# Attention scores with 64 contraction rows for each head of a pair, in place of 128 rows half filled with zeros

## The chip, the cores and the metric

The kernel runs on one core of one Trainium2 chip. The metric is device time in microseconds (us) for one execution of the whole program, lower is better. Before the change it is 3289.18 us, the median of 3 runs (3287.25 to 3290.65).

## The reference

The program is two layers over 4 sequences of 1024 tokens, 256 features: a state-space block, a mixture of experts, an attention block and a second mixture of experts, all in float32. Only the attention block is touched:

```python
EMBED_DIM, NUM_HEADS, HEAD_DIM, SCALE = 256, 16, 16, 256 ** -0.5
q = (x @ wq + bq).reshape(b, t, h, hd).transpose(0, 2, 1, 3)
k = (x @ wk + bk).reshape(b, t, h, hd).transpose(0, 2, 1, 3)
v = (x @ wv + bv).reshape(b, t, h, hd).transpose(0, 2, 1, 3)
scores = jnp.einsum('bhqd,bhkd->bhqk', q, k) * SCALE
probs = jax.nn.softmax(scores, axis=-1)
attn = jnp.einsum('bhqk,bhkd->bhqd', probs, v)
attn = attn.transpose(0, 2, 1, 3).reshape(b, t, d)
return attn @ wo + bo
```

Its input and its output are layer-normalised and added to the residual stream. There are 16 heads of 16 features, 1024 queries and 1024 keys in each of 4 batches.

## The kernel before, in words

`attention_stage` loops over 4 batches. Each engine has its program of a batch; they meet at semaphores.

**Operands.** A head's 16 query features are cut into a high and a low part in float32r, and so are the keys; with a row for a shift they fill up to 49 rows of a half of 64 partitions (HALF). Two heads, a pair, share the 128 partitions of QS[:, c, :]: head 2c in partitions 0 to 63, head 2c+1 in 64 to 127. KS has an entry for each head: KS[:, 2c, :] holds the keys of head 2c in the lower half and zeros in the upper, KS[:, 2c+1, :] the other way round. So a matmul over all 128 rows of QS and of one head's KS gives this head's scores. The zeros are written once ahead of the loop, by a memset on GpSimd (L1785) and one on VectorE (L1825). QS and KS are filled by "stacks": two matmuls with constant matrices (L2100, L2102) into a bank, which VectorE or ScalarE copies out (Q: L1905, L2033; K: L1902, L2029). A K stack holds two heads and is copied out by two instructions of 64 partitions each.

**Maxima (M).** The softmax takes the exact row maximum off. For a quad of 4 heads there are 64 units (4 heads, 8 query tiles of 128, 2 halves of 512 keys): a matmul (L2142) into one of NM = 3 banks MRING, and on VectorE a reduction to its maximum (L1940). `shifts` then takes the maxima (L1948), turns them with small matmuls (L2152) into rows of queries and adds them to QS (L1954).

**Scores (S).** For each quad there are 16 steps (2 groups of 512 queries, 8 key tiles of 128). A step has four score matmuls (L2209), one for each head, into NR = 4 banks RING, shared with the stacks and the projections; ScalarE takes the exponential of each (L2055). Then come the value matmuls of the step before (L2165): four heads, each with 17 columns, to the four column places of the bank PO; the trace has two records for each.

**Order on TensorE.** The batch opens with transposes and the projections for Q, K and V (L2114, L2125, L2131) and the stacks of the first 512 tokens; then the 64 maxima units of quad 0, with a late stack after every fourth; then quads 0 to 3. While quads 0 to 2 run, the maxima of the quad behind them are computed ahead: in their first 14 steps four or five units a step, put between the four score matmuls. At step 14 of a quad stand the shift matmuls. After the second step of each half-quad stand four transposes of outputs (L2175), which VectorE normalises; the last half of quad 3 has output projections too (L2183, L2191).

`put` and `mput` wait until the bank's last reader is through: for the n-th maxima unit, the reading of unit n - 3.

## Time and profile before

| | |
|---|---|
| profiled execution, first to last instruction | 3288.3 us |
| median of the timed runs | 3289.18 us |
| mean granted TensorE clock | 0.909 of full speed |
| TensorE busy with matmuls | 2745.1 us (83%) |
| VectorE busy | 1615.4 us (49%) |
| ScalarE busy | 1161.8 us (35%) |
| GpSimd busy | 652.4 us (20%) |
| attention stage, within the span | about 1356 to 2600 us |

PE is TensorE with its matmuls, PEld its weight loads, DVE is VectorE, ACT ScalarE, POOL GpSimd. The busy shares are means over four stages with different limits; the attention stage is four nearly equal batches of about 308 us. Matmuls are pipelined: a matmul of 512 columns is shown with about 0.40 us though the next one starts 0.23 us after it, so starts have to be read, not busy time.

### The profile page before, as it was taken

How to read it: one execution, taken by the hardware profiler on the slowest of the kernel's cores; microseconds unless marked ns; L12 is line 12 of the kernel's file. 1: busy time of each engine (PE TensorE's matmuls, PEld its weight loads, DVE VectorE, ACT ScalarE, POOL GpSimd, SP SyncE). 2: the span in 40 equal slices, each digit the busy share in tenths (PEclk: the TensorE clock that was granted, in tenths of full speed). 3: DMA queues.
4: the chain of work that ended last, by engine and by line, in shares of the span. 5: the costliest groups of instructions: out<-in, count | busy, mean ns of one | idle time of the engine just before them, and what ended most of it. 6: DMA issues, size and time to landing. Idle time of an engine off the chain costs nothing. (4 is left out here: it accounts for less than half of the span.)

```text
span 3288.3 us, 44133 instructions
## 1 busy us (share of the span) xinstructions
PE 2745.1 (83%) x12336; PEld 1721.4 (52%) x12361; DVE 1615.4 (49%) x3515; ACT 1161.8 (35%) x2314; POOL 652.4 (20%) x867
## 2 busy tenths in 40 slices
PE   6999999999688993289979997998899721999990
PEld 3677766677545773145444544554455421666660
DVE  3443333443622335788648846884787430222226
ACT  2333333233221122146744673565366400111112
POOL 1233322333271332200000000001000134111112
PEclk9999999999599997589999999999999755999995
DMA  8930000000221224100000000000000312111114
GB/s 212 164 7 0 0 0 0 0 0 0 69 96 32 89 88 144 30 1 1 1 1 1 1 1 2 1 1 2 1 1 1 125 67 81 47 45 45 45 46 156
DMA packets 117390, 131.89 MB, mean 40 GB/s; under 512 B 33960, under 2 KB 103304, under 8 KB 117000
## 3 DMA queue, kind: packets, MB, share of 16 engines
q1 hardware_dynamic: 104200, 94.53, 12.4%
q0 software_dynamic: 13056, 35.73, 3.1%
q8 instruction: 65, 1.06, 0.1%
q14 instruction: 69, 0.57, 0.1%
HBM read 69.34 MB, written 60.96 MB: 40 GB/s over the span
## 5 line engine op out<-in xcount | busy, mean ns | idle before, releaser
L1940 DVE TENSOR_REDUCE at_M<-at_MRING 128x1 f32<-128x512 f32 x1024 | 629.0, 680 | 97.3 <-PE at_MRING L2142 97.3
L2142 PE MATMUL at_MRING<-at_KS,at_QS 128*128 128x512 f32 x1024 | 440.4, 435 | 21.8 <-ACT at_KS L2029 6.2
L2209 PE MATMUL at_RING<-at_QS,at_KS 128*128 128x512 f32 x1024 | 398.7, 428 | 4.1 <-DVE at_QS L1954 3.4
L2055 ACT ACTIVATE at_PB<-at_RING 128x512 f32<-128x512 f32 x512 | 265.6, 603 | 178.7 <-PE at_RING L2209 176.9
L2209 PEld LDWEIGHTS at_RING<-at_QS,at_KS 128*128 128x128 f32 x1024 | 188.6, 191 | 219.5 <-issue 74.7
L2142 PEld LDWEIGHTS at_MRING<-at_KS,at_QS 128*128 128x128 f32 x1024 | 196.9, 193 | 160.6 <-DVE at_M L1940 123.9
L1338 DVE TENSOR_TENSOR ex_HH<-ex_SG,ex_PUP 128x176 f32<-128x176 f32 (+1 forms) x146 | 74.8, 512 | 363.5 <-PE ex_PUP L1365 363.5
L1315 ACT ACTIVATE ex_SG<-ex_PGA 128x176 f32<-128x176 f32 (+1 forms) x146 | 66.7, 457 | 526.3 <-PE ex_PGA L1365 526.3
L1365 PE MATMUL ex_PGA<-moe_WU,ex_XT 128*128 x584 | 203.0, 471 | 18.2 <-issue 10.2
L1405 PE MATMUL ex_PY<-moe_WD,ex_HT 128*128 (+1 forms) x864 | 210.4, 380 | 0.0
L1365 PE MATMUL ex_PUP<-moe_WU,ex_XT 128*128 x584 | 194.7, 456 | 0.0
L2055 ACT ACTIVATE at_H<-at_RING 128x512 f32<-128x512 f32 x256 | 139.7, 599 | 114.6 <-PE at_RING L2209 114.1
L1405 PEld LDWEIGHTS ex_PY<-moe_WD,ex_HT 128*128 128x128 f32 (+1 forms) x864 | 152.6, 190 | 15.0
L1792 POOL TENSOR_TENSOR at_VE<-at_MVX,at_EPSC 128x4 f32<-128x4 f32 x8 | 1.6, 200 | 776.6 <-DVE at_MVX L1841 776.6
L1303 POOL DMA_INDIRECT expert_rows<-ex_YO,ex_XG x144 | 141.7, 984 | 68.8 <-issue 68.8
L1359 PE MATMUL ex_PX<-ex_IDENT,ex_XG 128*128 128x128 f32 x296 | 57.1, 275 | 108.1 <-DMA ex_XG<-routed_rows 108.1
L1365 PEld LDWEIGHTS ex_PGA<-moe_WU,ex_XT 128*128 128x128 f32 x584 | 99.2, 191 | 87.7 <-issue 84.3
L2055 ACT ACTIVATE at_HT<-at_RING 128x512 f32<-128x512 f32 x256 | 141.0, 618 | 0.0
L1234 POOL DMA_INDIRECT routed_rows<-moe_XN,dp_POS x128 | 123.6, 966 | 81.2 <-DVE dp_POS L1168 42.4
L2165 PE MATMUL at_PO<-at_PB,at_VS 128*17 128x512 f32 x1024 | 134.8, 598 | 0.0
L2165 PE MATMUL at_PO<-at_H,at_VS 128*17 128x512 f32 x512 | 133.1, 598 | 0.0
L2165 PE MATMUL at_PO<-at_HT,at_VS 128*17 128x512 f32 x512 | 133.1, 598 | 0.0
(277 smaller groups left out, 4647.1 us busy)
## 6 DMA issues: line engine op xcount, KB each, us to landing
ex_XG<-routed_rows SPq DMA_DIRECT2D x160, 128.5 KB, 2.1
routed_rows<-mb_EMPTY SPq DMA_DIRECT2D x80, 256.0 KB, 9.2
cb_GY<-expert_rows SPq DMA_DIRECT2D x32, 512.0 KB, 5.1
moe_WU<-in_up SPq DMA_DIRECT2D x8, 1024.0 KB
X<-in_x SPq DMA_DIRECT2D x8, 512.0 KB, 3.5
moe_WD<-in_down SPq DMA_DIRECT2D x8, 512.0 KB
out<-X SPq DMA_DIRECT2D x8, 512.0 KB, 2.6
moe_WU<-in_up SPq DMA_DIRECT2D x8, 352.0 KB
```

The lines of the kernel that those rows point to most:

```text
L1234: g.indirect_dma_start(out=xs, out_offset=bass.IndirectOffsetOnAxis(ap=POS[:, n, t:t + 1], axis=0), in_=XN[:, t // GT, t % GT, :], in_offs ...
L1303: g.indirect_dma_start(out=ys, out_offset=bass.IndirectOffsetOnAxis(ap=XG[n][:, D:ROW].bitcast(U32), axis=0), in_=YO[n][:, :], in_offset=N ...
L1315: nc.scalar.activation(SG[m][:, :], PGA[m][:, 0:hid], ACT.Silu).then_inc(sg_ready, 1)
L1338: nc.vector.tensor_tensor(HH[m][:, :], SG[m][:, :], PUP[m][:, 0:hid], ALU.mult).then_inc(hh_ready, 1)
L1359: ins = nc.tensor.transpose(PX[:, k * P:(k + 1) * P], XG[n][:, k * P:(k + 1) * P], IDENT[:, :])
L1365: ins = nc.tensor.matmul(bank[m][:, 0:hid], XT[m][:, k, :], WU[:, e, k, at:at + hid], start=(k == 0), stop=(k == KD - 1))
L1405: ins = nc.tensor.matmul(PY[n % 2][:, 0:D], HT[n % 2][0:HP, c, :], WD[0:HP, here, c, :], start=(c == 0), stop=(c == HC - 1))
L1940: V.tensor_reduce(M2[:, j, qt, half:half + 1], bank[:, :], AX.X, ALU.max).then_inc(m_read, 1)
L2055: nc.scalar.activation(PB[(step * 4 + j) % PBUF], bank[:, :], ACT.Exp).then_inc(r_act, 1)
L2142: T.matmul(mput()[:, :], QS[:, c, qt * P:(qt + 1) * P], KS[:, quad * 4 + j, half * GROUP:(half + 1) * GROUP], start=True, stop=True).then_ ...
L2165: ins = T.matmul(PO[32 * j:32 * j + VW, :], VS[:, kt, head * VW:(head + 1) * VW], PB[(step * 4 + j) % PBUF], start=(kt == 0), stop=(kt == ...
L2209: T.matmul(put(("S", quad, g, kt, j))[:, :], KS[:, quad * 4 + j, kt * P:(kt + 1) * P], QS[:, c, g * GROUP:(g + 1) * GROUP], start=True, st ...
```

## The change

The two heads of a pair now share one entry of KS, as they do of QS, with no zeros. Each score and each maxima matmul takes only the 64 partitions of its head. The maxima units of a pair's heads alternate, and in a step both heads' scores stand next to each other, ahead of the maxima units. The two memsets go, and a K stack is copied out by one instruction.

```diff
-        KS = sb("KS", [P, AH_HEADS, SEQ], F32R)
+        KS = sb("KS", [P, PAIRED, SEQ], F32R)
...
+        def max_unit(n):
+
+            pair, rest = divmod(n, 2 * AT * HALVES)
+            return 2 * pair + rest % 2, rest // 2 // HALVES, rest // 2 % HALVES
...
-            nc.gpsimd.memset(KS[HALF[1], 0::2, :].bitcast(F32), 0.0).then_inc(k_zero, 1)
-            g.wait_ge(k_zero, 1)
...
-            V.memset(KS[HALF[0], 1::2, :].bitcast(F32), 0.0).then_inc(prep, 1)
...
-                            for h, rows in enumerate(HALF):
-                                ins = V.tensor_scalar(KS[rows, 2 * c + h, cols], bank[rows, :],
-                                                      ONE_ROW[rows, 0:1], None, ALU.add)
+                            ins = V.tensor_scalar(KS[:, c, cols], bank[:, :], ONE_ROW[:, 0:1],
+                                                  None, ALU.add)
...
-                            for h, rows in enumerate(HALF):
-                                ins = nc.scalar.activation(
-                                    KS[rows, 2 * c + h, cols], bank[rows, :], ACT.Identity,
-                                    bias=ONE_ROW[rows, 0:1])
+                            ins = nc.scalar.activation(KS[:, c, cols], bank[:, :],
+                                                       ACT.Identity, bias=ONE_ROW[:, 0:1])
...
                 def maxima(quad, n):
-                    j, qt, half = n // (AT * HALVES), n // HALVES % AT, n % HALVES
-                    c = quad * 2 + j // 2
-                    T.matmul(mput()[:, :], QS[:, c, qt * P:(qt + 1) * P],
-                             KS[:, quad * 4 + j, half * GROUP:(half + 1) * GROUP], start=True,
+                    j, qt, half = max_unit(n)
+                    c, rows = quad * 2 + j // 2, HALF[j % 2]
+                    T.matmul(mput()[:, :], QS[rows, c, qt * P:(qt + 1) * P],
+                             KS[rows, c, half * GROUP:(half + 1) * GROUP], start=True,
                              stop=True).then_inc(m_full, 1)
...
-                        for j in range(4):
-                            c = quad * 2 + j // 2
-                            T.matmul(put(("S", quad, g, kt, j))[:, :],
-                                     KS[:, quad * 4 + j, kt * P:(kt + 1) * P],
-                                     QS[:, c, g * GROUP:(g + 1) * GROUP], start=True,
-                                     stop=True).then_inc(r_full, 1)
+                        for pair in range(2):
+                            c = quad * 2 + pair
+                            for j, rows in enumerate(HALF):
+                                T.matmul(put(("S", quad, g, kt, 2 * pair + j))[:, :],
+                                         KS[rows, c, kt * P:(kt + 1) * P],
+                                         QS[rows, c, g * GROUP:(g + 1) * GROUP], start=True,
+                                         stop=True).then_inc(r_full, 1)
                             if quad < QUADS - 1:
                                 units = ahead(step)
-                                for n in units[len(units) * j // 4:len(units) * (j + 1) // 4]:
+                                for n in units[len(units) * pair // 2:
+                                               len(units) * (pair + 1) // 2]:
                                     maxima(quad + 1, n)
```

The waits on the semaphores `k_zero` and `prep` ahead of the loops are made to fit. VectorE's `maxima` uses `max_unit` too.

## Rows read from the trace of the kernel before

**Rows 1.** The page's costliest groups of instructions, VectorE's first.
```profile
L1940 DVE TENSOR_REDUCE at_M<-at_MRING 128x1 f32<-128x512 f32 x1024 | 629.0, 680 | 97.3 <-PE at_MRING L2142 97.3
```

**Rows 2.** Stretches of batch 0: length, then busy us by engine, clock, DMA.
```profile
1448.20:1458.00 9.80, 8.25 (x17) 2.90 (x15) 9.80 (x17) 1.36 (x2) 0.00 (x0) 0.93 0.00 1
...
1463.00:1467.00 4.00, 4.00 (x10) 3.16 (x11) 2.28 (x4) 2.40 (x4) 0.00 (x0) 0.51 0.00 0
...
1516.40:1569.70 53.30, 53.10 (x285) 27.30 (x281) 43.60 (x76) 34.06 (x68) 0.00 (x0) 1.00 0.00 1
```

**Rows 3.** Timeline of two steps of quad 1 (start us, us, engine).
```profile
1526.46 0.50 PE L2209 MATMUL at_RING<-at_QS,at_KS 128*128 128x512 f32 x1
1526.57 0.19 PEld L2142 LDWEIGHTS at_MRING<-at_KS,at_QS 128*128 128x128 f32 x1
1526.80 0.39 PE L2142 MATMUL at_MRING<-at_KS,at_QS 128*128 128x512 f32 x1
...
1527.22 3.08 DVE L1940 TENSOR_REDUCE at_M<-at_MRING 128x1 f32<-128x512 f32 x5 [0.44 <-PE at_MRING L2142]
...
1528.18 0.88 PE L2142 MATMUL at_MRING<-at_KS,at_QS 128*128 128x512 f32 x2
1528.57 0.19 PEld L2142 LDWEIGHTS at_MRING<-at_KS,at_QS 128*128 128x128 f32 x1 [0.41 <-DVE at_M L1940]
...
1528.99 1.05 PE L2165 MATMUL at_PO<-at_PB,at_VS 128*17 128x512 f32 x8
...
1529.98 0.50 PE L2209 MATMUL at_RING<-at_QS,at_KS 128*128 128x512 f32 x1
...
1531.70 0.40 PE L2142 MATMUL at_MRING<-at_KS,at_QS 128*128 128x512 f32 x1
...
1533.01 0.50 PE L2209 MATMUL at_RING<-at_QS,at_KS 128*128 128x512 f32 x1
```

**Rows 4.** Timeline of the last two steps of quad 0, TensorE.
```profile
1510.54 1.20 PE L2209 MATMUL at_RING<-at_QS,at_KS 128*128 128x512 f32 x4
...
1511.57 1.82 PE L2152 MATMUL at_MRING<-at_IDENTR,at_MP 128*97 128x128 f32 x16
...
1514.30 1.21 PE L2209 MATMUL at_RING<-at_QS,at_KS 128*128 128x512 f32 x4
...
1515.44 1.05 PE L2165 MATMUL at_PO<-at_PB,at_VS 128*17 128x512 f32 x8
```

**Rows 5.** Timeline of the K stacks of batch 0 and of the first maxima.
```profile
1396.06 0.40 PE L2100 MATMUL at_RING<-at_HI,at_STACK 128*128 128x512 f32 x1
...
1397.19 8.39 ACT L2029 ACTIVATE at_KS<-at_RING,at_ONE_ROW 64x512 fp32r<-64x512 f32 x12 [0.34 <-PE at_RING L2102]
...
1401.43 0.50 PE L2100 MATMUL at_RING<-at_HI,at_STACK 128*128 128x512 f32 x1 [0.67 <-ACT at_KS L2029]
...
1402.00 3.60 PE L2125 MATMUL at_RING<-at_HT,at_WQ 128*128 128x512 f32 x8
...
1417.58 1.38 ACT L2029 ACTIVATE at_KS<-at_RING,at_ONE_ROW 64x512 fp32r<-64x512 f32 x2 [1.33 <-PE at_RING L2102]
...
1419.09 0.79 PE L2142 MATMUL at_MRING<-at_KS,at_QS 128*128 128x512 f32 x1 [1.55 <-ACT at_KS L2029]
```

**Rows 6.** Timeline of VectorE at the start of quad 0.
```profile
1464.24 0.69 DVE L1940 TENSOR_REDUCE at_M<-at_MRING 128x1 f32<-128x512 f32 x1 [1.39 <-PE at_MRING L2142]
...
1466.80 0.69 DVE L1940 TENSOR_REDUCE at_M<-at_MRING 128x1 f32<-128x512 f32 x1 [0.16 <-PE at_MRING L2142]
```

**Rows 7.** Timeline of quad 3 of batch 0, TensorE and ScalarE.
```profile
1630.00 1.20 PE L2209 MATMUL at_RING<-at_QS,at_KS 128*128 128x512 f32 x4
...
1632.11 1.21 PE L2209 MATMUL at_RING<-at_QS,at_KS 128*128 128x512 f32 x4
...
1632.65 2.06 ACT L2055 ACTIVATE at_PB<-at_RING 128x512 f32<-128x512 f32 x4
```

**Rows 8.** Timeline of VectorE in the attention stage's preparation.
```profile
1367.87 1.23 DVE L1827 CAST at_STACK<-at_VS 128x2048 fp32r<-128x2048 f32 x1 [1.08 <-DMA at_VS<-in_stack]
```

## What I predicted, before the changed kernel was run

> **What bounds the kernel now.** Only the attention stage is touched, so I read that stage batch by batch: first the costliest groups of instructions, then a table of stretches for one batch, then the timeline of single steps, since only there can be seen which wait ends last. The costliest group is VectorE's reduction of a bank to row maxima, 1024 of 680 ns, idle 97.3 us for the maxima matmuls [rows 1]. In the table, a quad that works a quad ahead (1516.4 to 1569.7) takes 53.3 us, with TensorE busy 53.1 and VectorE 43.6 [rows 2]. By that row TensorE looks like the bound, and a change that runs its matmuls two at a time would be worth a lot. The timeline says otherwise [rows 3]. One step is four score matmuls (S) and four or five maxima matmuls (M) in turn, then eight records of value matmuls, about 1.0 us. In the step from 1526.46 to 1529.98 (3.52 us, five M), the first M starts 0.34 us after the first S, its reduction 0.42 later. The five reductions take 3.08 us, so (3.08 - 0.68)/4 = 0.60 us each. There are three M banks: the fifth M may not start before the second reduction is over, at 1527.22 + 0.60 + 0.68 = 1528.50. Its weight load waits for exactly this (1528.57), the matmul starts at 1528.66 (two in 0.88 us, each 0.40), the value matmuls 0.33 later, at 1528.99. So a five-M step is already set by VectorE from its first M on: 0.34 + 0.42 + 1.28 + 0.16 + 0.33 + 0.99 = 3.52. Faster matmuls between do nothing for it; only the place of the first M, the value matmuls and the hand-over count. A four-M step (1529.98 to 1533.01, 3.03 us) is set by TensorE: its fourth M starts 1.72 us after the first S; seven pitches of 0.23 us plus the first's 0.1 give that. By VectorE alone it could start at 0.34 + 0.42 + 0.68 + 0.16 = 1.60.
>
> **What the change does, part by part.** I take one of four equal batches and multiply by 4. The unknown is whether two matmuls with 64 contraction rows each, in different halves of the array, run side by side. No matmul of this trace has such a shape. The nearest row is the value matmuls: four of them, 17 columns each, go to four column places and eight records end 1.05 us after the first starts, though one lasts 598 ns, so matmuls in separate parts of the array do overlap [rows 3]. From below, a pair costs two pitches, 0.47 us (no overlap); from above, one pitch, 0.235. I take one pitch, since the overlapping row is the nearest.
>
> Steps with maxima ahead: the order within a step becomes S S M M S S M M (M). With overlap the first M stays at 0.34, so the eight five-M steps of a quad gain nothing and the six four-M steps gain 1.72 - 1.60 = 0.12 each. About one in six starts behind the normalising of the previous outputs on VectorE, so five: 0.6 us a quad, times 3 = 1.8. Bounds: without overlap the first M is 0.235 later, which costs about 7 x 0.235 + 5 x 0.12 = 2.2 us a quad, 6.7 a batch; above, no more than 2.2.
>
> Last two steps of such a quad (no maxima): the four S from 1510.54 are followed at 1511.57 by the shift matmuls, which also wait for VectorE, so I take nothing there. The four S from 1514.30 lead to value matmuls at 1515.44; two pairs in place of four save 2 x 0.235 = 0.47 [rows 4]. Times 3 = 1.4 (bounds 0 and 1.9).
>
> Writes of KS: a K stack is read out by one 128-partition instruction in place of two of 64. On ScalarE twelve halves take 8.39 us, 0.70 each [rows 5]; six whole ones take about 4.2. This readout holds back TensorE: the eight K stacks start at 1396.06 and the next projection at 1402.00, 5.94 us, where sixteen matmuls at 0.235 are 3.76. The readers then keep up (the eighth stack needs the fourth's bank at 1399.35; ScalarE is through with it at 1397.19 + 3 x 0.70 = 1399.29). Gain 5.94 - 3.76 = 2.2 (bounds 1.0, if a whole one costs more than a half, and 2.4). Before the first M, ScalarE's pair of halves (1417.58, 1.38 us) ends just ahead of the first M at 1419.09; one instruction saves 0.7 (0.6 to 0.8) [rows 5]. The late K stacks lie under the maxima and are free.
>
> First maxima of a batch: 64 units at 0.60 us, VectorE full; other order and shape cost nothing while it is. Between four M, two 128-row stack matmuls run, and so the array changes form twice a round. The hand-over from a full matmul to value matmuls took 0.33 against a pitch of 0.23 [rows 3], so 0.1 each; six pitches of 0.235 leave 1.0 us of a 2.4 us round, which covers this. Uncovered it would be 12 x 0.2 = 2.4 us a batch. The Trainium skill (TensorEngine Tiling (Array Packing), Key Properties) says that a change of tiling mode drains TensorE; this trace agrees in kind by the 0.1 us just read, and the sum would not differ while VectorE covers it.
>
> Start of quad 0: the clock is at 1.2 GHz (granted 0.51) [rows 2]. VectorE gets its first four reductions only every (1466.80 - 1464.24)/3 = 0.85 us [rows 6]; with pairs it runs at 0.60, so 3 x 0.25 = 0.8 gained (0 to 1.2).
>
> Last quad: no maxima. A step is 2.11 us on TensorE (1630.00 to 1632.11) while ScalarE's four exponentials take 2.06 with the last one's tail, (2.06 - 0.60)/3 = 0.49 apart, or 1.95 a step [rows 7]. The second engine is right behind, and the fourth S waits for its reading: a fourth S, the hand-over and the value matmuls and the next S's result (0.16 + 0.33 + 0.98 + 0.54) make 2.01; I take 2.03. So 12 steps x 0.08 = 1.0 (bounds 0 and 1.9). The steps with projections behind them wait for VectorE's reads; nothing.
>
> Preparation: both 6.9 us memsets go, but VectorE's next instruction waits 1.08 us for the DMA of the stack constants after them [rows 8]: nothing. Were that DMA not there, up to 6.9 once.
>
> Sum a batch: 1.8 + 1.4 + 2.2 + 0.7 + 0.8 + 1.0 = 7.9; four batches 31.6 us. Span 3288.26 - 31.6 = 3256.7, and the runs' median lies 0.92 above that span: **3257 us**, -1.0%.
>
> **The rivals.** *No overlap*, so that the new form does not do what it is for. The value matmuls speak against it; that they differ in columns, not rows, speaks for it. Ahead steps lose 6.7 and the last steps gain nothing, KS writes still give 2.9, and the last quad and its like 0: +3.8 a batch, +15, **3304 us**. This is the rival on the other side; it decides once a pair takes more than about 0.4 us.
>
> *Weights loaded late.* If a half's next weights can't load while that half still runs, a pair costs a load and a matmul: a load's start lies 0.11 us after the one before it at the step's head and 0.23 ahead of its matmul [rows 3], so about 0.11 + 0.22 = 0.33, and the first M comes 0.1 later. Then ahead steps lose 7 x 0.1 = 0.7 a quad and gain nothing in four-M steps (-2.1 a batch), the quad's last step gives 0.8, KS writes 2.9, the two small ones 1.5 together: 3.1 a batch, -12, **3277 us**. Against it: the load at 1526.57 begins inside the S matmul of 1526.46, for the same rows [rows 3]. The Trainium skill (TensorE: Matmul & The Clock Gate, What overlaps and what doesn't) says that a weight load overlaps running matmuls only where the row group differs, which speaks against this change; the load just named does not agree for whole-array matmuls, and no run here shows halves.
>
> *The clock.* After a stretch in which TensorE only did one M per 0.60 us the granted clock went from 2.4 to 1.2 GHz (0.93 over 1448.2 to 1458, then 0.51), and it stayed at 2.4 in the dense quads (1.00) [rows 2]. The change makes TensorE's work in those quads half as much array. Should the clock fall there, the 1.65 us of each step that are TensorE's (0.34 + 0.33 + 0.98) double: 1.65 x 42 steps, with about 1.2 x 16 for the last quad and 6 for the quads' ends, is 94 a batch, +377, less 32: up to **3634 us**; at half the time about 3445. It wipes out the gain if low for a twelfth of these quads. Against it: every step still has pairs and value matmuls all through, without the long idle stretches of the first maxima, and with the same number of instructions.
>
> *More than expected:* if the hand-over to the value matmuls (0.33) shrinks to a bare pitch, 0.1 less in each of 48 steps of a batch, -19 more: **3238 us**.
>
> **How the numbers follow.** Forecast 0.60, late weights 0.11, no overlap 0.13, clock 0.09, more than expected 0.07. A difference under 0.2% (6.6 us) can't be told from none here. The forecast's own range is 3248 (all upper bounds: 2.2 + 1.9 + 2.4 + 0.8 + 1.2 + 1.9 = 10.4 a batch, -42) to 3272. For 8 in 10 I go from 3238 to 3306, which leaves out the clock and some tails. Faster: 0.60 + 0.07 and most of late weights, 0.75; same 0.05, out of late weights and a half-way case; slower 0.20.
>
> **What would show it.** Pairs of S and of M that start within some 20 ns of each other; four S from first to value matmuls in about 0.67 us in a quad's last step; five-M steps still at 3.5 us and four-M steps at 2.9; VectorE's idle time ahead of the first reduction of a step unchanged at 0.44; KS writes of 128 partitions, half in number, and the second projection 2.2 us earlier in a batch; a granted clock of 1.00 in quads 1 and 2. Wrong I'd be if the first M of a step moved (every 0.1 us is 0.1 x 42 x 4 = 17 us), or if the clock fell.

## The result, and the profile after

| | before | after |
|---|---|---|
| median of the timed runs | 3289.06 us (3287.25 to 3290.65) | 3306.62 us (3302.75 to 3310.49) |
| ratio, 95% interval | | 1.0054 (1.004 to 1.0068) |
| profiled span, granted clock | 3288.3 us, 0.909 | 3308.7 us, 0.881 |

The change makes the kernel slower by 0.5%. I had forecast 3257 us, with a range from 3238 to 3306. The page of the kernel after shows VectorE's idle time ahead of the reductions at 136.1 us where [rows 1] have 97.3:

```profile
L1940 DVE TENSOR_REDUCE at_M<-at_MRING 128x1 f32<-128x512 f32 x1024 | 631.5, 682 | 136.1 <-PE at_MRING L2139 136.1
```

To see where that lies I cut each batch at landmarks of VectorE: its first copy of HT, the first reduction of quad 0's maxima, and the first instruction of `shifts` for each of the four quads; the fourth batch ends with its last normalised output. `shifts` of the next quad begins at step 14, so the last step of quads 0 to 2 lies in the stretch behind it, and the forecast is divided in the same way. Sums over the four batches, in us:

| stretch | before | after | difference | predicted |
|---|---|---|---|---|
| start of a batch to the first reduction | 174.9 | 163.2 | -11.7 | -11.6 |
| first maxima (64 units) to the first shift | 154.0 | 199.4 | **+45.5** | 0 |
| quad 0, to the shift for quad 1 | 209.6 | 212.5 | +2.9 | -5.6 |
| quads 1 and 2, to the shift for quad 3 | 426.0 | 417.9 | -8.1 | -8.6 |
| from the last shift to the next batch | 259.1 | 251.0 | -8.1 | -5.9 |
| sum | 1223.5 | 1244.1 | +20.6 | -31.6 |

Without the second line the change would have gained 25 us. The stretches of batch 0 of the kernel after (columns as in [rows 2]: TensorE's matmuls, its weight loads, VectorE, ScalarE, GpSimd, granted clock, DMA): first maxima, quad 0, quad 1:

```profile
1413.80:1463.90 50.10, 44.66 (x86) 18.85 (x85) 39.45 (x64) 7.70 (x12) 0.00 (x0) 0.52 0.00 1
1463.90:1516.40 52.50, 47.09 (x246) 20.74 (x248) 43.11 (x74) 29.51 (x57) 0.00 (x0) 0.87 0.00 1
1516.40:1568.70 52.30, 47.72 (x284) 18.86 (x280) 43.70 (x77) 33.92 (x66) 0.00 (x0) 1.00 0.01 1
```

The same stretch of first maxima before took 38.8 us at a clock of 0.94:

```profile
1419.90:1458.70 38.80, 34.28 (x87) 15.83 (x86) 38.44 (x64) 11.77 (x18) 0.00 (x0) 0.94 0.00 1
```

VectorE's busy time there is nearly the same (38.4 and 39.5 us for the same 64 reductions); what is new is that it stands idle for 10.7 us in place of 0.4, and a clock of 0.52, which is the 1.2 GHz level. In quad 1 the clock is 1.00 as before and a quad takes 1.0 us less.

The timeline of one round (four maxima units and one stack) after, at 1.2 GHz:

```profile
1420.51 0.79 PE L2139 MATMUL at_MRING<-at_KS,at_QS 64*128 64x512 f32 x1 [0.36 <-DVE at_M L1940]
1421.23 0.29 PEld L2097 LDWEIGHTS at_RING<-at_HI,at_STACK 128*128 128x128 f32 x1 [0.44 <-issue]
1421.23 0.79 PE L2097 MATMUL at_RING<-at_HI,at_STACK 128*128 128x512 f32 x1
1421.82 0.63 PE L2099 MATMUL at_RING<-at_LO,at_STACK 128*128 128x512 f32 x1
1422.38 1.22 PE L2139 MATMUL at_MRING<-at_KS,at_QS 64*128 64x512 f32 x3
1423.21 1.29 DVE L1940 TENSOR_REDUCE at_M<-at_MRING 128x1 f32<-128x512 f32 x2 [0.96 <-PE at_MRING L2139]
1423.96 0.79 PE L2139 MATMUL at_MRING<-at_KS,at_QS 64*128 64x512 f32 x1 [0.36 <-DVE at_M L1940]
```

From fourth maximum to fourth maximum it is a chain: 0.72 us to the stack matmul (the array changes form), 0.59 to the stack's second, 0.56 to the next three maxima (form again), 0.83 until the first of them can be reduced, 0.75 until that bank takes the next fourth maximum: 3.45 us, where four reductions at 0.60 take 2.4. A round is 1.05 us too long: 0.96 of it is VectorE's idle time, the rest is that the reduction behind it takes 0.68 us and not 0.60. This happens eleven times in batch 0, which makes 11.5 us; the stretch is longer by 50.1 - 38.8 = 11.3. The first round of batch 1 still ran at 2.4 GHz (the clock fell at 1729.9):

```profile
1726.35 4.87 DVE L1940 TENSOR_REDUCE at_M<-at_MRING 128x1 f32<-128x512 f32 x8 [1.06 <-PE at_MRING L2139]
1727.10 0.49 PE L2139 MATMUL at_MRING<-at_KS,at_QS 64*128 64x512 f32 x1 [0.55 <-DVE at_M L1940]
1727.52 0.50 PE L2097 MATMUL at_RING<-at_HI,at_STACK 128*128 128x512 f32 x1
1727.85 0.40 PE L2099 MATMUL at_RING<-at_LO,at_STACK 128*128 128x512 f32 x1
1728.18 1.80 PE L2139 MATMUL at_MRING<-at_KS,at_QS 64*128 64x512 f32 x4
```

Here the same hand-overs are 0.42, 0.33 and 0.33 us, and VectorE runs eight reductions without a gap: the cover that I had counted on is there at this clock. And the kernel before began the first maxima of batch 0 at 1.2 GHz (up to 1422.5), so its first round shows the whole-array form at that clock. The weight load of its fourth maximum, which starts together with it, comes first:

```profile
1420.66 0.29 PEld L2142 LDWEIGHTS at_MRING<-at_KS,at_QS 128*128 128x128 f32 x1 [0.65 <-DVE at_M L1940]
1421.26 0.63 PE L2100 MATMUL at_RING<-at_HI,at_STACK 128*128 128x512 f32 x1
1421.68 0.63 PE L2102 MATMUL at_RING<-at_LO,at_STACK 128*128 128x512 f32 x1
1422.11 1.06 PE L2142 MATMUL at_MRING<-at_KS,at_QS 128*128 128x512 f32 x3
1422.74 1.88 DVE L1940 TENSOR_REDUCE at_M<-at_MRING 128x1 f32<-128x512 f32 x3 [0.34 <-PE at_MRING L2142]
```

The same three hand-overs are 0.60, 0.42 and 0.43 us in place of 0.72, 0.59 and 0.56, and the idle time is 0.34 against 0.96 after. In a version below whose first maxima have 128 rows again (with the copy KZ), the fourth batch has two such whole-array rounds in a row at 1.2 GHz, with 0.37 and 0.38 us idle. So of the 0.96 a round, a little under 0.4 goes with the clock alone, and the rest, about 0.6, with the changes of form at that clock.

### The profile page after: what moved, and what is told of

Read it like the earlier page. It is cut to its first block and busy times, and to the rows that moved or that the text cites. A ratio compares the mean times of both kernels' runs of the same rounds, so it can differ in the third digit from the quotient of the medians.

```text
span 3308.7 us, 44066 instructions
## 1 busy us (share of the span) xinstructions
PE 2718.4 (82%) x12336; PEld 1621.3 (49%) x12361; DVE 1602.3 (48%) x3502; ACT 1121.1 (34%) x2262; POOL 645.5 (20%) x866
## 3 DMA queue, kind: packets, MB, share of 16 engines
q8 instruction: 66, 1.08, 0.1%
## 5 line engine op out<-in xcount | busy, mean ns | idle before, releaser
L1940 DVE TENSOR_REDUCE at_M<-at_MRING 128x1 f32<-128x512 f32 x1024 | 631.5, 682 | 136.1 <-PE at_MRING L2139 136.1
L2139 PE MATMUL at_MRING<-at_KS,at_QS 64*128 64x512 f32 x1024 | 402.9, 519 | 71.8 <-DVE at_M L1940 58.4
L2139 PEld LDWEIGHTS at_MRING<-at_KS,at_QS 64*128 64x128 f32 x1024 | 171.5, 215 | 265.0 <-DVE at_M L1940 251.1
L2207 PE MATMUL at_RING<-at_QS,at_KS 64*128 64x512 f32 x1024 | 268.6, 470 | 4.3 <-DVE at_QS L1954 3.4
L2207 PEld LDWEIGHTS at_RING<-at_QS,at_KS 64*128 64x128 f32 x1024 | 113.4, 190 | 231.0 <-issue 85.5
```

The source lines that it names most:

```text
L1940: V.tensor_reduce(M2[:, j, qt, half:half + 1], bank[:, :], AX.X, ALU.max).then_inc(m_read, 1)
L2139: T.matmul(mput()[:, :], QS[rows, c, qt * P:(qt + 1) * P], KS[rows, c, half * GROUP:(half + 1) * GROUP], start=True, stop=True).then_inc(m ...
L2207: T.matmul(put(("S", quad, g, kt, 2 * pair + j))[:, :], KS[rows, c, kt * P:(kt + 1) * P], QS[rows, c, g * GROUP:(g + 1) * GROUP], start=Tr ...
```

## The experiments

Each ratio below is to the kernel before, run beside it (medians 3289.1 to 3290.8 us). Two theories. **Height:** with 64-row maxima between the stacks the granted clock of the first maxima falls to 1.2 GHz, where it stays at 2.4 with 128 rows, zeros or not; the low clock and the changes of form together leave VectorE waiting. **Rival:** the clock is incidental, and what costs is the change's other work in this stretch: the alternation of forms alone, the unit order, or the writes of KS.

**One part alone, in the kernel before.** KS keeps its zeros, its writes and the old order; only quad 0's maxima matmuls take their head's 64 rows.

```diff
-                    T.matmul(mput()[:, :], QS[:, c, qt * P:(qt + 1) * P],
-                             KS[:, quad * 4 + j, half * GROUP:(half + 1) * GROUP], start=True,
+                    rows = slice(0, P) if quad else HALF[j % 2]
+                    T.matmul(mput()[:, :], QS[rows, c, qt * P:(qt + 1) * P],
+                             KS[rows, quad * 4 + j, half * GROUP:(half + 1) * GROUP],
+                             start=True,
```

> The kernel before, with one edit: the maxima matmuls of the first quad of each batch take only the 64 partitions of their head (QS and KS), in the old order; all else has 128 rows. Clock theory (half-height matmuls at one per 0.60 us let the granted clock stay at 1.2 GHz, and there each change between 64-row and 128-row matmuls is no longer covered by VectorE): from first maximum to shift a batch takes 49 to 50 us in place of 38.4, granted clock about 0.5 in it, total 3289 + 4 x 11 = 3330 to 3340. Rival (the loss comes from the order in pairs, or from something in the steps): this stretch stays at 38.4, total 3289.

Measured: 3334.99 us (3332.15 to 3339.45), ratio 1.0138 (1.0121 to 1.0155). The first maxima take 50.0 us in the first three batches and 51.1 in the fourth; each other line of the table is as before or up to 2.3 us shorter over the four batches. Its stretch and one of its rounds, in the timeline:

```profile
1417.50:1467.50 50.00, 48.69 (x88) 22.42 (x86) 39.34 (x64) 11.77 (x18) 0.00 (x0) 0.53 0.00 1
```

```profile
1431.77 0.79 PE L2100 MATMUL at_RING<-at_HI,at_STACK 128*128 128x512 f32 x1
1432.92 2.37 PE L2143 MATMUL at_MRING<-at_KS,at_QS 64*128 64x512 f32 x4
1433.75 2.48 DVE L1940 TENSOR_REDUCE at_M<-at_MRING 128x1 f32<-128x512 f32 x4 [0.96 <-PE at_MRING L2143]
```

So neither the order of units nor the writes are needed for the loss: 64 rows in place of 128 in these 256 matmuls alone cost 47 us over the four stretches (44 between the medians), and the idle time of a round is again 0.96.

**That part undone, in the kernel after.** A zero-filled copy KZ of the first two pairs' keys serves quad 0's maxima over 128 rows; it costs two more writes of 64 partitions for each stack of these pairs.

```diff
+        KZ = sb("KZ", [P, 4, SEQ], F32R)
...
+                            for h, rows in enumerate(HALF if c < 2 else ()):
+                                ins = V.tensor_scalar(KZ[rows, 2 * c + h, cols], bank[rows, :],
+                                                      ONE_ROW[rows, 0:1], None, ALU.add)
...
+                    if quad:
+                        q, k = QS[rows, c, :], KS[rows, c, :]
+                    else:
+                        q, k = QS[:, c, :], KZ[:, j, :]
```

ScalarE's copies get the same two writes, and GpSimd writes the zeros of KZ once ahead of the loop.

> The changed kernel, but the maxima matmuls of the first quad take 128 rows again, from a copy of four heads' keys with zeros in the other half (KZ); this costs two more 64-partition writes for the first two K stacks, about 1.4 us a batch ahead of the first maximum. Clock theory: the first maxima are back at 38.4 us a batch and a clock of 1, quad 0 takes 51 to 52, the other gains stay: 5 to 6 us a batch below the kernel before, 3265 to 3270. Rival (the change of array form as such costs, in the steps too, whatever the clock): still 3290 or more.

Measured: 3272.19 us (3269.44 to 3274.65), ratio 0.994 (0.9923 to 0.9956). Its first maxima in the table of stretches:

```profile
1418.90:1457.70 38.80, 34.57 (x87) 16.34 (x85) 38.42 (x64) 7.72 (x12) 0.00 (x0) 0.90 0.00 1
```

The first maxima are back at 38.7 to 39.3 us and the clock at 0.85 to 0.90, while quads 1 and 2 keep their gain (52.2 us each). The extra writes take the preparation back to 43.6 to 44.1 us a batch, 3.0 more than after where I expected 1.4, and so the total is just above the expected range.

**More work at the same height.** Each maxima matmul of quad 0 is issued twice into its bank, so the result is the same and TensorE is busier.

```diff
+                    bank = mput()
+                    for again in range(1 if quad else 2):
+                        ins = T.matmul(bank[:, :], QS[rows, c, qt * P:(qt + 1) * P],
+                                       KS[rows, c, half * GROUP:(half + 1) * GROUP],
+                                       start=True, stop=True)
+                    ins.then_inc(m_full, 1)
```

> The changed kernel, but each maxima matmul of the first quad is issued twice into its bank (same result), so TensorE does twice the 64-row work there. If more matmul work alone lifts the clock: granted clock near 1 in the first maxima, 39 to 42 us there, about 3265 to 3275, although TensorE has more to do. If twice the half-height work is not enough: clock still 0.5, a round of four units then takes about 3.45 + 4 x 0.43 less what VectorE hides, some 4 to 5 us, 55 to 70 us in the stretch, 3330 or more. The rival that alternation as such costs, whatever the clock, gives 50 us or more too, but at a clock near 1.

Measured: median 3306.76 us over ten runs (3289.11 to 3310.68), ratio 1.0034 (1.0016 to 1.0052). Three runs lie at 3289 to 3291 and seven at 3305.6 to 3310.7. The profiled run shows both conditions in one program, batch 0 and batch 3:

```profile
1416.50:1460.90 44.40, 39.46 (x148) 19.71 (x146) 39.81 (x65) 7.71 (x12) 0.00 (x0) 0.92 0.00 1
2336.20:2397.70 61.50, 60.32 (x148) 31.93 (x146) 41.06 (x66) 7.70 (x12) 0.00 (x0) 0.52 0.00 1
```

With twice the matmuls the stretch is *shorter* than after's where the clock stays at 2.4 GHz (44.4 against 50.1), and 17 us longer than that where it falls. At 2.4 GHz the doubled 64-row matmuls with their changes of form cost 6 us, where the single ones cost 11 at 1.2; the low clock is a necessary part of that loss. Batches 0 to 2 had 0.92 and batch 3 had 0.52. The same instructions ran at either level in one program, so this experiment gives both prices, but no certain way to keep the clock, and neither expectation came true as a whole.

**The alternation taken away.** All twelve late stacks go ahead of the first maximum; the maxima stay at 64 rows.

```diff
-                for n in range(4 * AT * HALVES):
-                    maxima(0, n)
-                    if n % 4 == 3 and n // 4 < len(later):
-                        stack(later[n // 4][0])
+                for name, _ in later:
+                    stack(name)
+                for n in range(4 * AT * HALVES):
+                    maxima(0, n)
```

> The changed kernel, but the twelve late stacks of a batch run ahead of the first maxima, not between them: no change of array form in that stretch. They cost 7 to 8 us there. Clock theory with uncovered changes of form: the clock is still at 1.2 GHz, but a maximum every 0.60 us fits (a matmul takes 0.43), so 38.4 us in the stretch, total 3 us a batch below the changed kernel, about 3295. If half-speed matmuls alone make the stretch long, without the alternation: it stays near 50, total 3335.

Measured: 3288.15 us (3286.07 to 3290.32), ratio 0.9992 (0.9982 to 1.0002). Its first maxima in the table of stretches, and VectorE's timeline inside:

```profile
1421.40:1459.80 38.40, 36.51 (x64) 16.93 (x61) 38.35 (x64) 1.00 (x2) 0.00 (x0) 0.54 0.00 1
```

```profile
1431.62 9.05 DVE L1940 TENSOR_REDUCE at_M<-at_MRING 128x1 f32<-128x512 f32 x15
```

The clock is down (0.54), and VectorE has no gap all the same: one 64-row matmul per reduction is quick enough at 1.2 GHz. The low clock alone costs nothing here; it costs with the stacks between. This run does not say what brings the clock down: it fell 4.0 to 4.7 us after the start of the last stack matmul, but with 128-row maxima alone (before, and with KZ) it fell as well, 3.8 to 9.9 us after it. And every kernel with 64-row maxima between the stacks changes form twice a round. So it is shown that going to 64 rows in this stretch brings the clock down, but not whether the 64 rows do it or the changes of form that come with them: no run has the one without the other between the stacks. What the stacks cost ahead of the maxima (45.7 to 46.4 us to the first reduction, against 39.9 to 41.5) eats half of what this wins.

**The writes of KS apart.** The kernel after, with each K stack copied out in two instructions of 64 partitions, as before.

```diff
-                            ins = nc.scalar.activation(KS[:, c, cols], bank[:, :],
-                                                       ACT.Identity, bias=ONE_ROW[:, 0:1])
+                            for rows in HALF:
+                                ins = nc.scalar.activation(KS[rows, c, cols], bank[rows, :],
+                                                           ACT.Identity,
+                                                           bias=ONE_ROW[rows, 0:1])
```

VectorE's copies are divided in the same way.

> The changed kernel, but a K stack is copied out by two instructions of 64 partitions again. By my sum this takes 2.2 us (eight K stacks) and 0.7 us (ahead of the first maximum) a batch: projections to first maximum 2.9 us longer, total 3307 + 11.6 = 3318. Rival (TensorE or VectorE set that stretch, the wider writes gave nothing): 3307.

Measured: 3323.56 us (3321.08 to 3325.18), ratio 1.0101 (1.0086 to 1.0117). The time from a batch's start to the first reduction is 45.08, 42.87, 43.03 and 43.46 us, 11.2 more in all than after; the whole copies were predicted to be worth 11.6. The spans of the two kernels differ by 13.1 us: these 11.2, 2.7 more in the first maxima, and less than 1 elsewhere.

**The old order.** The kernel after with 64 rows, but the units in the old order (all of a head's, then the next head's) and a step's scores and maxima in turn.

```diff
-                    j, qt, half = max_unit(n)
+                    j, qt, half = n // (AT * HALVES), n // HALVES % AT, n % HALVES
...
+                                if quad < QUADS - 1:
+                                    units = ahead(step)
+                                    at = 2 * pair + j
+                                    for n in units[len(units) * at // 4:
+                                                   len(units) * (at + 1) // 4]:
+                                        maxima(quad + 1, n)
```

> The changed kernel with 64 rows, but with the order of before: maxima units head by head, and in a step one score matmul and then its share of maxima. If the gain in quads 1 and 2 (1.03 us each) comes from pairs side by side: steps of four maxima are back near 3.0 us, only the quad's last step keeps its 0.47, so 52.7 to 53.2 us a quad, total 3308 to 3314. If 64 rows alone, in any order, give it (a score and a maxima matmul of different halves overlap too): 52.2 as in the changed kernel, 3307. The first maxima stay at 50 us by the clock theory in both.

Measured: 3293.61 us (3289.93 to 3296.93), ratio 1.001 (1.0001 to 1.002). The first maxima still take 49.7 to 50.1 us, so the unit order has no part in that loss. But quads 1 and 2 take 51.0 us each, less than before (53.3) and after (52.2), which neither theory had. Two steps that follow each other, VectorE's lines and the start of the second step on TensorE, say how:

```profile
1583.58 3.08 DVE L1940 TENSOR_REDUCE at_M<-at_MRING 128x1 f32<-128x512 f32 x5 [0.44 <-PE at_MRING L2139]
1586.90 2.48 DVE L1940 TENSOR_REDUCE at_M<-at_MRING 128x1 f32<-128x512 f32 x4 [0.24 <-PE at_MRING L2139]
```

```profile
1586.34 0.50 PE L2207 MATMUL at_RING<-at_QS,at_KS 64*128 64x512 f32 x1
1586.34 0.50 PE L2139 MATMUL at_MRING<-at_KS,at_QS 64*128 64x512 f32 x1
```

Where the first maximum belongs to the *other* half than the first score, both start at 1586.34, and VectorE waits 0.24 us in place of 0.44. (The timeline names no halves; which half a matmul has follows from the kernel's order.) With the old units this happens for a part of the steps only.

**The end of the extra writes' cost.** KZ as above, and TensorE waits for the last of quad 0's K stacks only ahead of the 33rd unit, which is the first that reads it.

```diff
-                for c in range(2):
-                    wait_read(pe, i, seat[("ST", HALVES - 1, 1, c)][0])
+                wait_read(pe, i, seat[("ST", HALVES - 1, 1, 0)][0])
...
+                    if n == 2 * AT * HALVES:
+                        wait_read(pe, i, seat[("ST", HALVES - 1, 1, 1)][0])
                     maxima(0, n)
```

> The hybrid (first quad's maxima with 128 rows from the zero-filled copy KZ, all else as in the changed kernel), and TensorE waits for the second pair's keys only before the 33rd maxima unit, which is the first to read them. VectorE's writes for the first pair end about 0.7 us before ScalarE's for the second. If that wait stands on the path: projections to first maximum 0.5 to 0.8 us shorter a batch, total 3272 - 3 = 3269. If VectorE's writes end last anyway: no change.

Measured: 3269.48 us (3267.59 to 3275.27), ratio 0.9943 (0.9929 to 0.9956). The preparation is 42.2 to 43.8 us in place of 43.6 to 44.1; against the version without the late wait that is inside the spread of the runs. Its quad 0 takes 50.87, 52.51, 50.86 and 53.27 us, and this spread tells something about quad 0 (below).

**Whom a score is paired with.** Two kernels on this base with scores and maxima strictly in turn; a table picks, for every place of a step, a maximum of the other half than the score ahead of it, or of the same half. Nothing else differs; `first` stands here for the number in the kernels, 1 for the other half and 0 for the same.

```diff
+        for step in range(AHEAD_STEPS):
+            for at in range(len(ahead(step))):
+                side = (at + first) % 2
+                if at == 4:
+                    side, extra = extra, 1 - extra
+                head = len(max_units) // (2 * AT * HALVES) * 2 + side
+                done = sum(u[0] == head for u in max_units)
+                max_units.append((head, done // HALVES, done % HALVES))
```

Same half:

> The same kernel as the crossed one, with the one difference that the maxima matmul behind each score matmul uses the same half of the array. Theory of the first maximum: it can't start beside the score, 0.34 as before, so 52.2 us a quad and 3269 in all. If the interleaving as such helps, whatever the halves: as the crossed one.

Other half:

> The hybrid with the late wait, but in the steps every score matmul is followed at once by a maxima matmul of the other half of the array (score low half, maximum high half, score high, maximum low, and so on), by a table of units made for it. Theory: what counts in a step is how late its first maximum starts; side by side with the first score it starts 0.11 us after it in place of 0.34, so every one of 14 steps a quad is 0.23 shorter: 52.2 - 3.2 = 49.0 us a quad, less where VectorE normalises: 49.0 to 49.6; total 3269 - 4 x 3 x 3 = 3231 to 3240. If it is the interleaving as such that helped in the run with the old order (51.0): 51.0, total 3255.

Measured: same half 3276.21 us (3266.65 to 3280.62), ratio 0.9959 (0.9943 to 0.9975), quads 1 and 2 at 52.2 us; other half **3244.32 us** (3237.61 to 3246.77), ratio 0.986 (0.9843 to 0.9876), quads 1 and 2 at 49.7 to 49.8. A four-maxima step of each, same half first:

```profile
1536.02 0.51 PE L2235 MATMUL at_RING<-at_QS,at_KS 64*128 64x512 f32 x2
1536.36 0.40 PE L2165 MATMUL at_MRING<-at_KS,at_QS 64*128 64x512 f32 x2
1536.79 2.48 DVE L1958 TENSOR_REDUCE at_M<-at_MRING 128x1 f32<-128x512 f32 x4 [0.43 <-PE at_MRING L2165]
```

```profile
1548.07 0.50 PE L2235 MATMUL at_RING<-at_QS,at_KS 64*128 64x512 f32 x1
1548.08 0.73 PE L2165 MATMUL at_MRING<-at_KS,at_QS 64*128 64x512 f32 x2
1548.64 2.48 DVE L1958 TENSOR_REDUCE at_M<-at_MRING 128x1 f32<-128x512 f32 x4 [0.23 <-PE at_MRING L2165]
```

The first maximum starts 0.34 us behind the first score, or 0.01. Of the 0.33 us, 0.13 is lost again: the first maximum's reduction starts 0.56 us behind it where it was 0.43 (1548.08 to 1548.64, 1536.36 to 1536.79). A quad gains 2.45 us, 0.175 for each of its 14 steps, which is the 0.20 less of VectorE's idle time, less what the rest of a step gives back; I had expected 0.23 a step. The medians of the two lie 32 us apart, but the five runs of the same-half kernel fall into two at 3267 and three at 3276 to 3281 us, which nothing here explains; the two profiled executions, 3265.6 and 3242.8 us, lie 22.8 apart, 19.6 of it in quads 1 and 2 and 5.1 in quad 0. This is the best version: 1.4% faster than before, 1.9% faster than the change as made.

## Why the prediction was wrong

**The step that failed** is the first maxima of a batch: "64 units at 0.60 us, VectorE full; other order and shape cost nothing while it is", with the changes of form at 0.1 us each, covered by 1.0 us of slack a round. I priced that hand-over and the six pitches of 0.235 from rows at 2.4 GHz. At that clock the stretch is still covered (the eight gapless reductions from 1726.35). But the shape itself changed what clock is granted: the stretch went from 0.94 to 0.52, and at 1.2 GHz the round's chain is 3.45 us, longer than VectorE's 2.4. It cost 45.5 us, all of the forecast gain and 14 more. The experiment with 64 rows alone in the kernel before (+47 us), and the one that undoes them in the kernel after (back to 38.7 to 39.3 us), show the cause; the one without alternation shows that the low clock needs the stacks between to do harm. Even the "uncovered" case that I wrote down, 2.4 us a batch, was priced at 2.4 GHz; it was 11.4.

The slack was mis-sized too. I counted TensorE's pitches, but with three banks the round is a chain through VectorE: fourth maximum, two stack matmuls, next maximum, its reduction, the bank's release. As an estimate from rows at 2.4 GHz, before it is 0.81 (1423.48 to 1424.29) + 0.44 + 0.74 = 1.99 us, and after it is 1.08 (1727.10 to 1728.18) + 0.44 + 0.74 = 2.26, where 0.44 and 0.74 are read in a step of quad 1 (1535.23 to 1535.67 to 1536.41). So the slack was 0.4 us a round and not 1.0, and the changes of form left 0.14 of it.

**The rival about the clock** was right in kind and wrong in place. I put it in the dense quads, where the clock stayed at 1.00, and argued from the work that TensorE does *there*. The rows had pointed elsewhere: the clock falls at the end of the first maxima, once the stacks between are over [rows 2]. The clock fell at the end of that stretch already before. I read that row as a property of a bare maxima stretch and did not ask what halving the rows does beside it. Its price, 94 us a batch, was that of the wrong place.

**Overlap of the two halves**, the unknown on which the forecast rested, is real. Pairs start together and the steps came out as worked out. Two steps of quad 1 after, the first with four maxima and the second with five, beside [rows 3]:

```profile
1534.89 0.51 PE L2207 MATMUL at_RING<-at_QS,at_KS 64*128 64x512 f32 x2
1535.00 0.19 PEld L2139 LDWEIGHTS at_MRING<-at_KS,at_QS 64*128 64x128 f32 x2
1535.23 0.40 PE L2139 MATMUL at_MRING<-at_KS,at_QS 64*128 64x512 f32 x2
1535.67 2.48 DVE L1940 TENSOR_REDUCE at_M<-at_MRING 128x1 f32<-128x512 f32 x4 [0.44 <-PE at_MRING L2139]
...
1536.41 0.50 PE L2139 MATMUL at_MRING<-at_KS,at_QS 64*128 64x512 f32 x1 [0.31 <-DVE at_M L1940]
...
1536.84 0.61 PE L2162 MATMUL at_PO<-at_H,at_VS 128*17 128x512 f32 x2
...
1537.82 0.50 PE L2207 MATMUL at_RING<-at_QS,at_KS 64*128 64x512 f32 x2
...
1541.35 0.50 PE L2207 MATMUL at_RING<-at_QS,at_KS 64*128 64x512 f32 x2
```

2.93 us with four maxima (2.9 forecast) and 3.53 with five (3.5); the idle time ahead of the first reduction is unchanged at 0.44. In a quad's last step the scores take 0.66 us to the value matmuls (1519.77 to 1520.43), with 0.67 forecast and 1.14 in [rows 4]:

```profile
1519.77 0.73 PE L2207 MATMUL at_RING<-at_QS,at_KS 64*128 64x512 f32 x4
1520.43 1.05 PE L2162 MATMUL at_PO<-at_PB,at_VS 128*17 128x512 f32 x8
```

Quads 1 and 2 gained 8.1 us of 8.6.

**Weights loaded late** is refuted: the loads for the first two maxima begin at 1535.00, inside the two score matmuls of 1534.89 that hold the same rows. The Trainium skill (TensorE: Matmul & The Clock Gate, What overlaps and what doesn't) lets a load overlap only where the row group differs; the trace of after does not agree for halves either. Where the form changes, however, the load does wait: the stack's at 1421.23 starts together with its matmul, and the weight side of TensorE is idle for 0.44 us ahead of it. The Trainium skill (TensorEngine Tiling (Array Packing), Key Properties) says that a change of tiling mode drains the engine; here the trace agrees that a change costs time. The hand-overs into and out of the stacks are 0.72 and 0.56 us at 1.2 GHz against 0.60 and 0.43 in the same places of the whole-array kernel, and 0.42 and 0.33 at 2.4 GHz against 0.34 and 0.24. The 0.1 us that I had taken for each is right at 2.4 GHz.

**Writes of KS and the start of the first maxima.** The eight K stacks and the copies, beside [rows 5]:

```profile
1393.95 0.40 PE L2097 MATMUL at_RING<-at_HI,at_STACK 128*128 128x512 f32 x1
...
1395.08 3.71 ACT L2028 ACTIVATE at_KS<-at_RING,at_ONE_ROW 128x512 fp32r<-128x512 f32 x6 [0.34 <-PE at_RING L2099]
...
1397.68 1.88 PE L2122 MATMUL at_RING<-at_HT,at_WQ 128*128 128x512 f32 x4
```

3.73 us from the first stack matmul to the projection (3.76 forecast, 5.94 before). This piece is the same in all four batches, and so is the 0.7 ahead of the first maximum (4.40 to 3.70 us from the last stacks to the first reduction, in the three batches where the clock was up before). The stretch gained 11.7 us of 11.6, and splitting the copies again took 11.2 back. By batches, though, it is 5.1, 1.8, 1.8 and 3.0 where I had 2.9 each: the start of a batch moved by up to 1.2 us either way, and before lost 1.1 in batch 0 to the low clock. That these cancel in the sum is luck. The preparation's memsets were worth nothing, as forecast, since the DMA of the stack constants ends last there, only with a longer wait than in [rows 8]:

```profile
1366.89 1.23 DVE L1828 CAST at_STACK<-at_VS 128x2048 fp32r<-128x2048 f32 x1 [8.39 <-DMA at_VS<-in_stack]
```

**Quad 0** was forecast at -1.4 us a batch up to the shift for quad 1 and lost 0.7. The first gain came: nine reductions run without a gap, where [rows 6] have a pitch of 0.85, and the ninth ends 0.8 us sooner after the shift than before, as forecast. But the clock, low at the shift before and after, rises later: 13.4, 18.7, 15.5 and 14.1 us behind it in the four batches, against 8.2 to 9.3 before, and the value matmuls of these steps run at 1.2 GHz. VectorE's timeline after, then the same of the version with KZ and the late wait, whose clock rose 8.2 us behind the shift in batch 0:

```profile
1469.43 5.47 DVE L1940 TENSOR_REDUCE at_M<-at_MRING 128x1 f32<-128x512 f32 x9 [1.38 <-PE at_MRING L2139]
1476.98 2.48 DVE L1940 TENSOR_REDUCE at_M<-at_MRING 128x1 f32<-128x512 f32 x4 [2.08 <-PE at_MRING L2139]
```

```profile
1460.94 5.47 DVE L1948 TENSOR_REDUCE at_M<-at_MRING 128x1 f32<-128x512 f32 x9 [1.38 <-PE at_MRING L2155]
1466.85 2.48 DVE L1948 TENSOR_REDUCE at_M<-at_MRING 128x1 f32<-128x512 f32 x4 [0.43 <-PE at_MRING L2155]
```

The granted clock after, from the start of these reductions to the next group:

```profile
1470.00:1477.00 7.00, 7.00 (x25) 3.38 (x25) 4.92 (x10) 3.69 (x8) 0.00 (x0) 0.50 0.01 2
```

In the other it is 0.50 from 1460 to 1463 and 1.00 from 1464 on. An idle time of 2.08 us against 0.43: that is 1.65 us, and it is what separates quads 0 of 52.5 from those of 50.9. At the same rise of 8.2 us quad 0 takes 52.17 us before and 50.87 with halves, a gain of 1.3, so the forecast part came and the later rise took more than it. The loss does not come from the low clock of the first maxima: with 64 rows in those alone and 128 in quad 0, the clock rose after 7.3 to 10.3 us, as it does before. With 64 rows in quad 0 it rose after 8.1 to 8.3 us in 6 batches of the 36 profiled, and after 11.9 to 18.7 in the others. Why in one batch and not in another stays open.

**The last quad** gave 8.1 us where 5.9 were forecast (the table counts the last step of quad 2 here), and that the two lie so near is luck. Up to its twelfth step it gained 1.0 us a batch where the forecast had 1.5, half of it in the last step of quad 2; plain steps came out as taken (from 1637.22 to 1641.28 two steps, 2.03 each), but those with outputs in them gave nothing. The steps with projections lost 0.35 in three batches. The other 4.2 us come from the clock: from the last value matmuls to the next batch, where the change alters no matmul, the three stretches took 18.0 to 18.3 us in place of 19.5 to 19.8, with a granted clock of 0.83 to 0.87 in place of 0.78 to 0.80. The kernel with 64 rows in the first maxima alone, whose last quad is as before, has 19.4 us at 0.77 twice and 18.0 at 0.88 once; the one with the split copies, whose scores are halves, has 18.3 at 0.84 and 0.85 and 19.5 at 0.80. So either form can have either clock there. Why halves have the higher one more often is not shown.

**More than expected** did not come: the value matmuls start 0.43 us behind the last maximum (1536.41 to 1536.84), which itself starts 0.06 us after the first reduction ends (1535.67 + 0.68 = 1536.35). Before it was the same, and my reading of [rows 3] was off: I put the fifth maximum at 1528.66, but it starts with its weight load at 1528.57, so the release was 0.06 and not 0.16, and the hand-over 0.42 and not 0.33. The two slips cancel in the sum for a step. The 0.33 holds behind a maximum that did not have to wait (1531.70 to 1532.03). With "S S M M" taken as given I looked for more in the wrong place. "Wrong I'd be if the first M of a step moved" named the right quantity, and I only thought of it moving later. Paired with a score of the other half it moves 0.33 us earlier, which the two last experiments put at 2.45 us a quad.

## What to carry to other kernels

When an edit makes matmuls use less of the array, look first at the stretch where TensorE is sparsest, not where it is busiest: there the granted clock may fall, and every hand-over in a round, along the chain of waits and not by TensorE's pitches alone, has to be priced at 1.2 GHz before calling it covered. Where a light stretch alternates with whole-array work, keep its matmuls at full height (zeros are fine) or move the alternation out of it. And once two half-array matmuls can run side by side, pair the one whose result is waited for with the first one of a step, not with its like.

## What I had not expected of the hardware

- The same 64 maxima matmuls with the same non-zero data, and the same stacks between them, ran at a granted clock of 0.94 in 38.8 us with 128 rows, half of them zero, and at 0.53 in 50.0 us with 64 rows. The 64 rows come with two changes of form a round, and which of the two counts for the clock is open.
- With twice as many 64-row matmuls the granted clock was 0.92 in three batches and 0.52 in the fourth of the same run, with 44.4 and 61.5 us for the same instructions.
- A matmul that feeds another engine's chain and one that doesn't can share a start even when they go to different buffers with a semaphore each: 1586.34 and 1586.34, or 1548.07 and 1548.08.
- A matmul of one half can start ahead of one of the other half that stands before it in the program. In the same-half kernel the order is score, maximum (low half), score, maximum (high half); both scores start at 1536.02 to 1536.03 and both maxima at 1536.36 to 1536.37. So even there the scores run as a pair.
- A copy of 512 columns out of a bank took no longer for 128 partitions than for 64: six of 128 took 3.71 us where twelve of 64 took 8.39 [rows 5].
